# Cross attention scores on four row tiles of 32 rows, and a later residual addition on VectorE

## The edit

The scores of a bank's four heads are no longer four neighbouring heads of 128 rows: bank g now holds the heads whose channels lie in rows 32g to 32g+31 of both halves, two heads of each. Each product has 32 rows, 128 columns of queries and 256 columns of keys; there are 24 of them in place of 12 with 512, ordered so that neighbouring instructions use different row groups and banks. There is one release for the four banks in place of four, and one wait for the four banks of the tile before. The heads are laid out in that order everywhere after the scores, by a permutation of Wv, bv and Wo on the host. On DVE the residual addition goes behind the last subtraction of the tile.

```diff
@@ project: head masks of the second cross attention in the new order
-                    heads = slice(m * HC, (m + 1) * HC)
+                    own = hmask[:].rearrange("p (g j) -> p g j", j=2)
                     for b in range(B):
-                        dve.tensor_scalar(ksel[:, m, b, heads], hmask[:], kbar[:, m, b:b + 1], 1.0 / KEYS,
-                                          ALU.mult, ALU.mult)
-                    ins = dve.tensor_copy(qsel[:, m, heads], hmask[:])
+                        dve.tensor_scalar(ksel[:, m, b, :].rearrange("p (g m j) -> p m g j", m=KC, j=2)[:, m], own,
+                                          kbar[:, m, b:b + 1], 1.0 / KEYS, ALU.mult, ALU.mult)
+                    ins = dve.tensor_copy(qsel[:, m, :].rearrange("p (g m j) -> p m g j", m=KC, j=2)[:, m], own)
@@ attend, GpSimd
-                    wait(pool, s_s, 5 * n - 5)
+                    wait(pool, s_s, 2 * n - 2)
@@ attend, TensorE
-                    for g in range(NG):
-                        m, h0 = g * HB // HC, g * HB % HC
-                        wait(pe, s_sub, 5 * n - 4 + g)
-                        keys = [part[:, b, m, h0:h0 + HB, :].rearrange("p h k -> p (h k)") for part in kmain]
-                        split_product(pe, psS[:, g, :], [((q1[:, b, m, :], q1l[:, b, m, :]), keys)]).then_inc(s_s, 1)
+                    wait(pe, s_sub, 5 * n - 1)
+                    for m in range(KC):
+                        for part, (q, keys) in enumerate(((q1, kmain[0]), (q1, kmain[1]), (q1l, kmain[0]))):
+                            for g in range(NG):
+                                rows, heads = slice(RW * g, RW * (g + 1)), slice(2 * g, 2 * g + 2)
+                                mm = pe.matmul(psS[:, g, m * 2 * KMAIN:(m + 1) * 2 * KMAIN], q[rows, b, m, :],
+                                               keys[rows, b, m, heads, :].rearrange("p h k -> p (h k)"),
+                                               start=(part == 0), stop=(part == 2))
+                    mm.then_inc(s_s, 1)
...
-                        mm = split_product(pe, psS[:, NG, m * HC * RW:(m + 1) * HC * RW],
+                        mm = split_product(pe, psS[:, NG, :].rearrange("p (g m x) -> p m g x", m=KC, x=2 * RW)[:, m],
                                            [((q1[:, b, m, :], q1l[:, b, m, :]), keys)])
@@ attend, VectorE
+                    dve.wait_ge(s_s, 2 * n + 1)
                     for g in range(NG):
-                        dve.wait_ge(s_s, 5 * n + g + 1)
                         dve.tensor_reduce(mx[:, b, g * HB:(g + 1) * HB],
                                           psS[:, g, :].rearrange("p (h k) -> p h k", k=KMAIN), AX.X, ALU.max)
                     if have2:
                         normalise()
-                    dve.wait_ge(s_s, 5 * n + NG + 1)
+                    dve.wait_ge(s_s, 2 * n + 2)
...
-                        if have2 and g == 2:
-                            output()
                     dve.tensor_tensor(pr[:, b, :, 0:KREST], rests, mx[:, b, :, None].to_broadcast([P, H, KREST]),
                                       ALU.subtract).then_inc(s_sub, 1)
+                    if have2:
+                        output()
@@ layout, on the host
+    places = np.arange(D).reshape(KC, NG, 2 * DH).swapaxes(0, 1).reshape(-1)
     for layer in range(2):
+        a[f"L{layer}_xattn_Wv"] = a[f"L{layer}_xattn_Wv"][places]
+        a[f"L{layer}_xattn_bv"] = a[f"L{layer}_xattn_bv"][places]
+        a[f"L{layer}_xattn_Wo"] = a[f"L{layer}_xattn_Wo"][:, places]
```

## The computation

```python
# both cross attentions; H = 16 heads, DH = 16 channels, 154 keys
x = x + tanh(g_xattn[l]) * xattn(layernorm(x), ctx, ctx, Wq, bq, Wk, bk, Wv, bv, Wo, bo)

scores = einsum('bhqd,bhkd->bhqk', q, k) / sqrt(16)
probs = softmax(scores, axis=-1)
ctx = einsum('bhqk,bhkd->bhqd', probs, v)
out = ctx.transpose(0, 2, 1, 3).reshape(B, S, 256) @ Wo.T + bo
# then: mixture of experts after the first, a two-layer local-attention transformer after the second
```

## Where the time went without the edit

| what | before |
|---|---|
| time, median of 3 (lowest to highest) | 1995.71 us (1994.01 to 1999.34) |
| profiled execution: its own time, span | 1994.69 us, 1992.9 us |
| PE busy | 1650.1 us (83% of the span) |
| PEld busy | 1260.0 us (63%) |
| DVE busy | 1187.7 us (60%) |
| ACT busy | 882.6 us (44%) |
| POOL busy | 905.3 us (45%) |
| granted clock of PE, mean of the execution | 0.934 |
| score matmuls of `attend`, 128 rows (L104), first and last start | 65.8 us and 1195.3 us |
| window 1130 to 1150 us (second cross attention): PE, DVE, ACT busy of 20 us, granted clock | 18.91, 14.57, 10.51; 1.00 |

### Profiler output for the unedited kernel

How to read it: one execution, slowest core, us unless ns; L and a number is a source line. 1 busy time by engine, 2 the same in 40 slices (tenths; PEclk the granted TensorE clock), 3 DMA queues, 4 the chain that set the end, 5 groups by cost and what they waited for, 6 DMA issues and landing times. The chain is left out here.

```text
span 1992.9 us, 34501 instructions
## 1 busy us (share of the span) xinstructions
PE 1650.1 (83%) x10796; PEld 1260.0 (63%) x10797; DVE 1187.7 (60%) x3305; ACT 882.6 (44%) x2065; POOL 905.3 (45%) x918
## 2 busy tenths in 40 slices
PE   3899876799999999904429995799999989999985
PEld 2577633577777777602117773588888778888874
DVE  6577569433333333378677774777667766777652
ACT  1466531233333333301105552566666656666651
POOL 4233242477777777504011114555554545545530
PEclk8999988899999999957759998899999999999998
DMA  2233222166665547381020003000000220000001
GB/s 75 97 115 124 89 98 65 54 198 201 220 210 179 179 145 251 121 337 33 0 80 10 1 2 98 1 2 1 1 1 2 86 78 15 1 1 2 1 1 43
DMA packets 84958, 160.40 MB, mean 80 GB/s; under 512 B 19372, under 2 KB 61408, under 8 KB 81760
## 3 DMA queue, kind: packets, MB, share of 16 engines
q1 hardware_dynamic: 66016, 103.69, 15.7%
q0 software_dynamic: 18816, 55.07, 8.4%
HBM read 115.81 MB, written 42.81 MB: 80 GB/s over the span
## 5 line engine op out<-in xcount | busy, mean ns | idle before, releaser
L1583 PE MATMUL ex_psG<-dp_wgu,ex_xT 128*128 x672 | 244.2, 486 | 0.2
L1626 DVE TENSOR_TENSOR ex_hd<-ex_sg,ex_psG 128x176 f32<-128x176 f32 x168 | 56.8, 338 | 279.0 <-ACT ex_sg L1613 279.0
L1556 POOL DMA_INDIRECT moe_outs<-ex_yo,ex_idxs x168 | 165.9, 988 | 87.8 <-issue 53.5
L1550 POOL DMA_INDIRECT ex_xg<-moe_rows,ex_idxb x168 | 163.2, 971 | 52.1 <-issue 44.5
L1589 PE MATMUL ex_psD<-dp_wd,ex_hT 128*128 x672 | 172.6, 379 | 0.6 <-ACT ex_hT L1608 0.6
L2255 ACT ACTIVATE tf_pm<-tf_pm,tl_nb,tl_rqk 128x256 f32<-128x256 f32 x256 | 151.3, 596 | 15.5 <-DVE tl_nb L2398 15.2
L1589 PEld LDWEIGHTS ex_psD<-dp_wd,ex_hT 128*128 128x128 f32 x672 | 127.7, 190 | 44.7 <-issue 0.8
L1583 PEld LDWEIGHTS ex_psG<-dp_wgu,ex_xT 128*128 128x128 f32 x672 | 114.4, 190 | 63.9 <-issue 14.5
L807 ACT ACTIVATE ad_pT<-ad_psT 128x512 f32<-128x512 f32 x160 | 92.0, 596 | 118.4 <-PE ad_psT L730 118.4
L2023 POOL TENSOR_TENSOR tl_rl<-tl_mv,tf_eps 128x1 f32<-128x1 f32 x32 | 6.5, 204 | 284.1 <-DVE tl_mv L2502 284.1
L677 POOL TENSOR_TENSOR ad_xb<-keep_x_sb,at_gbo 128x256 f32<-128x256 f32 x32 | 23.2, 726 | 230.4 <-DVE keep_x_sb L851 230.4
(11 more groups left out here) (365 smaller groups left out, 4591.2 us busy)
## 6 DMA issues: line engine op xcount, KB each, us to landing
dp_wgu<-L_ffn_guT SPq DMA_DIRECT2D x64, 352.0 KB
co_a<-moe_outs SPq DMA_DIRECT2D x16, 1024.0 KB
dp_wd<-L_ffn_dT SPq DMA_DIRECT2D x64, 176.0 KB
ad_raw<-tf_split SPq DMA_DIRECT2D x16, 426.5 KB
tfw_hi<-ad_high SPq DMA_DIRECT2D x16, 426.5 KB, 2.5
tfw_lo<-ad_low SPq DMA_DIRECT2D x16, 426.5 KB, 2.9
ea_wqkv_hi<-tfw_hi SPq DMA_DIRECT2D x2, 1536.0 KB, 6.1
ea_wqkv_lo<-tfw_lo SPq DMA_DIRECT2D x2, 1536.0 KB, 9.3
```

The lines of the kernel that those rows point to most:

```text
L1550: pool.indirect_dma_start(out=xg[:, t.s, :], out_offset=None, in_=dp.rows, in_offset=bass.IndirectOffsetOnAxis(ap=idxb[:, t.s:t.s + 1], ax ...
L1556: pool.indirect_dma_start(out=dp.outs, out_offset=bass.IndirectOffsetOnAxis(ap=idxs[:, u.s:u.s + 1], axis=0), in_=yo[:, u.s, :], in_offset ...
L1583: mm = pe.matmul(psG[:, a.par, 0:2 * EI], xT[:, a.par, k, :], wgu[:, bass.ds(expert_a % RING, 1), k, :], start=(k == 0), stop=(k == KC - 1))
```

## On the chip

Run time went down by 0.9%.

| | before | changed |
|---|---|---|
| time, median (lowest to highest) | 1995.70 us (1994.01 to 1999.34) | 1977.39 us (1977.37 to 1980.44) |
| ratio, with its 95% interval | 1 | 0.991 (0.9892 to 0.9927) |
| span of the profiled execution, mean granted clock | 1992.9 us, 0.934 | 1975.7 us, 0.929 |
| PE busy | 1650.1 us | 1601.9 us |
| DVE busy | 1187.7 us | 1180.8 us |

What follows compares the result with a forecast made beforehand. PE set the pace before; with one release after scores of 3.0 us, DVE's maxima and context would end last. Sixteen tiles in each cross attention add 21 + 17 = 38 us: 2033 us predicted, range 1988 to 2052 us.

Steps and rivals of the forecast that it cites:

- two row groups side by side gain nothing: Transformer's scores: 24 matmuls of 64 rows in alternating row groups took 2.93 us, so 3.0 us for the 24 here.
- The chain of the tile: Second cross attention: DVE's maxima start at 3.0, normalisation ends at 6.58, value product starts about 6.7: 1.3 us more per tile.
- The sum: Both cross attentions, sixteen tiles each: 1.3 and about 1.05 us more per tile, 21 + 17 = 38 us.
- A second, smaller term: DVE's maxima in a tile of the second cross attention: 2.75 us after the scores' release.
- The other side that the forecast named: Attention tiles: four row groups together, scores 0.9 us, perhaps 0.5 us less per tile, 1980 us; faster by over 0.3%: 0.18.
- Moving the residual addition costs nothing: DVE's tile: the move frees the fourth subtraction early, shortens ACT's wait and costs nothing, as DVE would idle before the next scores.

## Review

### Why the prediction was wrong

The main cause of the gain: the 24 score matmuls of 32 rows run four at a time. At full clock the scores are released 1.04 us after their start; the 12 matmuls of 128 rows took PE 2.8 us. Most of that becomes time only together with the later residual addition: the row tiles alone gave 4.8 us, the later addition alone nothing, both 18.3 us. A tile fell from 10.87 to 10.26 us in the first cross attention and to 10.08 us in the second, and the kernel from 1995.70 to 1977.39 us. With the same 24 instructions ordered one row group after the other the release came at 2.05 us, the tile of the second attention took 11.10 us and the kernel 2007.13 us, slower than before the change.

- **The step that failed: "two row groups side by side gain nothing", hence 3.0 us for the scores.** The 3.0 us for the 24 score matmuls came from the transformer's scores in the kernel before, 24 matmuls of 64 rows in 2.93 us. In that stretch, 1244 to 1248 us, the granted clock was 0.50, that is 1.2 GHz, and PE had just stood idle for 1.41 us. The same line at 1408.76 us, with a granted clock of 1.00 (2.4 GHz), needs 1.69 us from the first start to the end of the last pair, 0.12 us a pair. That is the time of one matmul of 256 columns, so the pairs ran at once there; at half clock too, where a pair took 0.213 us and a single matmul of 512 columns 0.42 us. The Trainium skill, page "TensorE: Matmul & The Clock Gate", section "Part 3: Packing small matmuls — row/col tiling", gives 3.07 times for four row tiles with 512 columns. The trace agrees, here with 256 columns: from the first start to the end of the last score matmul 0.99 us in place of 3.00 us for the 128-row matmuls, 3.0 times.
- **The chain of the tile was right for the second attention.** The forecast held that, with one release for four banks, DVE's four maxima and the context would end last. They do: the value product of the second attention waits 0.96 us for the context. With the same matmuls one row group after the other the release came at 2.05 in place of 1.04 us, and the tile grew by as much (11.10 against 10.08 us). An estimate that carries this on to 3.0 us gives 12.0 us, near the 12.2 us of the forecast. That slower order wasn't wholly in turn, so no run had scores of 3.0 us. With the normalisation put after the second maximum the wait for the context was gone and the tile took 9.45 us. In the first attention the chain didn't end last: there the same move left the tile at 10.26 us.
- **The sum with the measured size.** The value product came 4.41 us after the scores' start in place of 5.37 (-0.96); from it to the next scores 5.67 in place of 5.50 us (+0.17). Together -0.79 us a tile. A second, smaller term was off as well: the four maxima took 2.48 in place of 2.75 us, since the 2.75 had been the pace of PE's banks, 0.69 us each.
- **The other side that the forecast named is near what happened**: with four row groups at once it had scores of 0.9 us, a tile bound by ACT's copy of the context and PE's chain, 0.5 us less per tile, 1980 us. The first attention is bound so (PE waits 1.01 us for the copy). In the second DVE's context ends last, and PE waits only 0.21 us for the copy; ACT doesn't round transformer weights there, which takes it 0.91 us a tile in the first.
- **"Moving the residual addition costs nothing" held, its worth was missed.** In the kernel before it changed nothing (1996.11 us), as PE's chain ended last. With the row tiles it is worth some 14 us: without it the changed kernel took 1991.83 us and the tile 10.53 us, because the fourth subtraction, behind the wait for PE's output product, delayed both ACT's exponentials and the next scores.
- **Where the rest of PE's saving went.** PE's scores shrank by 2.0 us a tile (3.00 to 0.99 us), the tile by 0.61 and 0.79. Most of the remainder became waiting of PE: 1.01 us for ACT's copy in the first attention, 0.96 us for DVE's context in the second.

What stays open: the 19.7 us that the two attentions gained between their first and last residual additions left 17.2 us in the span. At the start of the first attention the granted clock between 70 and 80 us was 0.55 in place of 1.00, and its first residual addition came 1.2 us later. The clock was low there in every kernel with row tiles: 0.57 with the residual addition put back, 0.64 with the context normalised earlier, 0.50 with the row groups in turn; it was 1.00 with the moved addition alone. But with 0.64 the first addition came at 92.1 us, as early as before the change (92.2 us). So the clock isn't shown to be what delayed it, and what lowered the clock stays open too.

### What to carry to other kernels

A row's duration on TensorE is a price only together with the granted clock of its own stretch: before taking one from another stage, look the same line up where the clock is 1.00. Products over few rows pay when neighbouring instructions use different row groups and banks; the order of the loops alone was worth 30 us here (2007.13 against 1977.39 us). Once a stage gets faster, ask which release ends last afterwards: a move that is worth nothing before (the late residual addition) can then be worth more than the faster matmuls alone.

### What the runs showed of the hardware

- With row groups in turn, two groups still overlapped: 24 matmuls of 0.115 to 0.12 us each, 2.8 us in series, were released after 2.05 us. By the trace a row group's first matmul started 0.35 us after the first of the group before (1127.87, 1128.22), when that group had run three of its six.
- With 32-row scores, more time passed between the 128-row value products and the scores: 1.09 us from the start of the last run of value products (1125.83) to the next scores (1126.92), in place of 0.92 us before (1116.15 to 1117.07), with no wait in the trace. The Trainium skill, page "TensorEngine Tiling (Array Packing)", section "Key Properties", says that a change of tiling mode drains the engine; these 0.17 us agree with it, and no run tried another cause.
- Four maxima over banks that are all there take 2.48 us in a row, while those over banks released one by one take 2.75 us: they start 0.69 us apart (1118.05, 1118.74, 1119.43), and PE's three matmuls for a bank take as long.
